# The first three rounds of a pipelined graph kernel in another order

**Profile.** How to read it: one execution, slowest core, us unless ns; L and a number is a source line. 1 busy time by engine, 2 the same in 40 slices (tenths; PEclk the granted TensorE clock), 3 DMA queues, 4 the chain that set the end, 5 groups by cost and what they waited for, 6 DMA issues and landing times.

```text
span 635.2 us, 10166 instructions
## 1 busy us (share of the span) xinstructions
PE 611.3 (96%) x2938; PEld 497.9 (78%) x2938; DVE 507.3 (80%) x1158; ACT 413.3 (65%) x780; POOL 369.7 (58%) x304
## 2 busy tenths in 40 slices
PE   6889899999999999999999999999999999999993
PEld 5668678888888888888888888888888888888882
DVE  4876879797988979788897978879788897967577
ACT  5856675847667585766758667585767758564551
POOL 1644463857656585665657666565765657564343
PEclk9999999999999999999999999999999999999997
DMA  8531222032232202222230231313023120000001
GB/s 284 190 100 67 83 84 84 18 103 81 66 99 83 99 17 84 98 66 99 79 103 17 83 99 66 99 44 124 30 83 96 69 99 0 17 0 1 18 1 50
DMA packets 37519, 47.28 MB, mean 74 GB/s; under 512 B 1504, under 2 KB 19040, under 8 KB 37504
## 3 DMA queue, kind: packets, MB, share of 16 engines
q1 hardware_dynamic: 37408, 47.00, 22.2%
q0 software_dynamic: 96, 0.10, 0.2%
HBM read 42.90 MB, written 4.19 MB: 74 GB/s over the span
## 4 chain that ended last, share of the span: by engine, by line
PE 90%; DVE 5%; ACT 2%; issue 1%; DMA 1%; POOL 0%; SPq 0%; POOLq 0%; DVEq 0%; ACTq 0%
PE ps_tok L1146 11%; PE ps_tok L1151 11%; PE ps_r L1024 6%; PE ps_r L1026 6%; PE ps_r L1025 6%; PE ps_z L1026 6%; PE ps_z L1024 6%; PE ps_z L1025 6%; PE ps_tok L1019 5%; PE ps_b L1024 3%; PE ps_b L1026 3%; PE ps_b L1025 3%; PE ps_b L1019 3%; PE ps_hn L1026 3%; PE ps_in L1025 3%; PE ps_in L1024 3%
## 5 line engine op out<-in xcount | busy, mean ns | idle before, releaser
L547 POOL TENSOR_TENSOR h_lo<-h,h_hi 128x512 fp32r<-128x512 f32 x64 | 82.8, 1294 | 110.8 <-ACT h_hi L575 110.8
L557 POOL TENSOR_TENSOR z_h<-z_gate,h 128x512 f32<-128x512 f32 x80 | 109.4, 1367 | 45.9 <-ACT z_gate L724 45.9
L575 ACT ACTIVATE tok_hi<-ps_tok 128x512 fp32r<-128x512 f32 x64 | 38.3, 599 | 105.9 <-PE ps_tok L1019 105.9
L1005 DVE SCALAR_TENSOR_TENSOR r_hn<-ps_hn,gru_bias,r_gate 128x512 f32<-128x512 f32 x80 | 60.0, 750 | 46.7 <-ACT r_gate L714 46.4
L1146 PE MATMUL ps_tok<-edges,tok_hi 128*128 (+1 forms) x320 | 87.9, 397 | 1.5 <-DVE tok_lo L740 1.4
L663 ACT ACTIVATE ps_in<-ps_in,gru_bias 128x512 f32<-128x512 f32 x80 | 52.7, 659 | 55.7 <-DVE ps_in L905 55.5
L1151 PE MATMUL ps_tok<-edges,tok_lo 128*128 (+1 forms) x320 | 87.6, 396 | 0.0
L497 POOL TENSOR_TENSOR adjt_lo<-adjt_in,adjt_hi 128x512 fp32r<-128x512 f32 x56 | 71.2, 1291 | 3.5 <-ACT adjt_hi L575 3.5
L1146 PEld LDWEIGHTS ps_tok<-edges,tok_hi 128*128 128x128 f32 x320 | 59.7, 188 | 16.1 <-DVE tok_lo L740 1.7
L1151 PEld LDWEIGHTS ps_tok<-edges,tok_lo 128*128 128x128 f32 x320 | 60.1, 188 | 14.5
L740 DVE TENSOR_TENSOR tok_lo<-ps_tok,tok_hi 128x512 fp32r<-128x512 f32 x64 | 44.3, 692 | 32.2 <-ACT tok_hi L575 30.1
(11 more groups left out here) (139 smaller groups left out, 1581.0 us busy)
## 6 DMA issues: line engine op xcount, KB each, us to landing
adjt_in<-in_adj_t_dram SPq DMA_DIRECT2D x14, 1024.0 KB, 5.1
adj_in<-in_adj_dram SPq DMA_DIRECT2D x14, 1024.0 KB, 5.4
xt_in<-in_x_t_dram SPq DMA_DIRECT2D x16, 256.0 KB, 2.6
x_in<-in_x_dram SPq DMA_DIRECT2D x16, 256.0 KB, 2.8
out_dram<-y_out SPq DMA_DIRECT2D x15, 256.0 KB, 2.3
adjt_in<-in_adj_t_dram SPq DMA_DIRECT2D x4, 256.0 KB, 5.8
adj_in<-in_adj_dram SPq DMA_DIRECT2D x4, 256.0 KB, 6.5
second_adjt<-in_adj_t_dram SPq DMA_DIRECT2D x1, 1024.0 KB, 7.9
```

Source lines behind the costliest of these rows:

```text
L547: nc.gpsimd.tensor_tensor(h_lo[new][:], h[new][:], raw(h_hi[new][:]), ALU.subtract).then_inc(s_h_lo, 1)
L557: nc.gpsimd.tensor_tensor(z_h[:], z_gate[:], h[own][:], ALU.mult).then_inc(s_zh, 1)
L575: return nc.scalar.activation(dst, src, ACT.Copy)
L1005: nc.vector.scalar_tensor_tensor(out=r_hn[:], in0=ps_hn[:], scalar=bhh_cols[:, 2:3], in1=r_gate[:], op0=ALU.add, op1=ALU.mult).then_inc(s_ ...
```

**Old kernel.**

- time, median of 3 runs: 637.23 us (637.15 to 637.76)
- profiled execution, its own time: 637.05 us
- its span: 635.2 us
- TensorE busy (PE): 611.3 us, 96%
- VectorE busy (DVE): 507.3 us, 80%
- ScalarE busy (ACT): 413.3 us, 65%
- GpSimd busy (POOL): 369.7 us, 58%
- PE's share of the chain that ended last: 90%

**Task.**

```python
def L0(x, adj, weight, bias):
    adj_norm = adj / (jnp.sum(adj, axis=-1, keepdims=True) + 1e-08)
    h_neigh = jnp.einsum('bnm,bmf->bnf', adj_norm, x)
    h_concat = jnp.concatenate([x, h_neigh], axis=-1)
    return relu(jnp.einsum('bnk,ko->bno', h_concat, weight) + bias)

def L1(x, adj, mask, weight, w_ih, w_hh, b_ih, b_hh):
    A = (adj != 0).astype(x.dtype)
    h = x
    for l in range(5):
        m = jnp.einsum('bnd,de->bne', h, weight[l])
        agg = jnp.einsum('bij,bid->bjd', A, m)
        gi, gh = agg @ w_ih.T + b_ih, h @ w_hh.T + b_hh   # thirds r, z, n of both
        r, z = sigmoid(i_r + h_r), sigmoid(i_z + h_z)
        n = tanh(i_n + r * h_n)
        h = (1 - z) * n + z * h
    return h * mask[..., None]

x = layernorm(x + L0(x, adj, ...))
x = layernorm(x + L1(x, adj, nodemask, ...))
```

**Patch.** It reorders the work of `first()` and of windows 0 to 2; from window 3 on the order is the one before. In `first()`: the transposed features are loaded, split and multiplied in two halves; the loads of `w0` and of three small tensors move to other queues and places; the split of the first products comes after adjacency blocks 0 and 1 instead of after 1 and 3; the neighbour sums wait block by block; row sums of blocks 2 and 3 are made by VectorE (`tensor_reduce`); the edge masks move behind the statistics and the norm. In the windows: the first state of young graphs is split straight from its PSUM bank (`ps_b[1]`), its float32 copy is made one slot later; new states are computed ahead of other VectorE work in window 1; `edges_of` of window 1 goes ahead of `r_hn`; row sums of graph 1 are spread; in window 0 the transposed state goes to `ps_b[1]`, and its product starts on the high part alone. Five warming transposes are left out. The diff, cut to its core:

```diff
-        WARM = 16
+        WARM = 11
...
+        def before_candidate(w, slot):
+            return (w.first, slot) in ((1, 4), (2, 0))
+        def turned_bank(w):
+            return ps_b[1] if w.leads() else ps_tok
...
-            load_xt(0)
+            for half in range(2):
+                ts = slice(half * 2 * P, (half + 1) * 2 * P)
+                sp.dma_start(xt_in[:, ts], xt[0][:, ts]).then_inc(s_first_xt[half], 16)
...
                 for half in range(2):
-                    for j in (2 * half, 2 * half + 1):
-                        act.wait_ge(s_first_adjt[j], 16)
-                        evacuate(adjt_hi[:, j, :], adjt_in[:, j, :]).then_inc(s_adjt_hi, 1)
-                    y_hi_of(half, half + 1)
-                for c in range(C):
-                    if c == C - 1:
-                        act.wait_ge(s_nsum, 1)
-                        evacuate(mean_t[:], ps_b[2][:]).then_inc(s_nsum_out, 1)
+                    ts = slice(half * 2 * P, (half + 1) * 2 * P)
+                    act.wait_ge(s_first_xt[half], 16)
+                    evacuate(xt_hi[:, ts], xt_in[:, ts]).then_inc(s_xt_hi if half else s_first_xt_hi, 1)
+                for j in range(C):
+                    act.wait_ge(s_first_adjt[j], 16)
+                    evacuate(adjt_hi[:, j, :], adjt_in[:, j, :]).then_inc(s_adjt_hi, 1)
+                    if j < 2:
+                        y_hi_of(j, j + 1)
+                for c in (0, 1):
                     act.wait_ge(s_first_adj[c], 16)
                     row_sum_of(c, adj_in)
+                act.wait_ge(s_nsum, 1)
+                evacuate(mean_t[:], ps_b[2][:]).then_inc(s_nsum_out, 1)
...
-                    if w.makes_parts() and slot == 0:
+                    if w.makes_parts() and slot == 0 and w.first > 1:
                         xt_hi_of_batch()
+                    if before_candidate(w, slot):
+                        agg_hi_of(slot)
                     if w.unit_before(slot):
                         act.wait_ge(s_npre, w.units(slot))
                         nc.scalar.activation(ps_in[:], ps_in[:], ACT.Tanh,
                                              bias=bih_cols[:, 2:3]).then_inc(s_n, 1)
+                    if slot == 0 and 1 <= w.first < 3:
+                        act.wait_ge(s_h0_lo, w.young(1, 1))
+                        evacuate(h[0][:], ps_b[1][:]).then_inc(s_h0, 1)
+                    if w.unit(slot) and not before_candidate(w, slot):
+                        agg_hi_of(slot)
+                    if slot == 0 and w.first == 1:
+                        xt_hi_of_batch()
...
-                            for c in (0, 1, 2):
-                                row_sum_of(c, second_adj)
+                            row_sum_of(0, second_adj)
...
                         if slot == 1 and w.leads():
+                            row_sum_of(2, second_adj)
                             mean_t_of_batch()
+                            row_sum_of(3, second_adj)
...
-                        if w.ramps():
-                            h0_of_batch()
...
+                    if slot == 4 and w.ramps():
+                        act.wait_ge(s_x1t, w.prepared(1, 1))
+                        evacuate(h_hi[0][:], ps_b[1][:]).then_inc(s_h0_hi, 1)
...
+                own_of(0)
+                for c in (2, 3):
+                    dve.wait_ge(s_first_adj[c], 16)
+                    nc.vector.tensor_reduce(row_sum[:, c:c + 1], adj_in[:, c, :], mybir.AxisListType.X,
+                                            ALU.add).then_inc(s_row_sum, 1)
+                own_of(1)
                 row_inverse(1)
...
-                product_low((0, 1))
+                product_low((0,))
+                first_edges((0, 1))
                 norm1(w)
-                product_low((2,))
+                first_edges((2, 3))
...
+                    if slot in (0, 2) and w.first == 1:
+                        new_state(slot)
...
+                    if slot == 0 and w.first == 1:
+                        xt_lo_of_batch()
...
+                    if slot == 1 and w.first == 1:
+                        edges_of(range(C))
                     if w.unit(slot):
                         dve.wait_ge(s_r, w.units(slot + 1))
                         nc.vector.scalar_tensor_tensor(out=r_hn[:], in0=ps_hn[:], scalar=bhh_cols[:, 2:3],
                                                        in1=r_gate[:], op0=ALU.add, op1=ALU.mult).then_inc(s_rhn, 1)
...
-                    if slot == 1 and w.first == 1:
-                        edges_of(range(C))
+                    if slot == 4 and w.first == 1:
+                        h0_lo_of(w.prepared(1, 1))
...
+                pe.wait_ge(s_first_xt_lo, 1)
+                own_products(0)
                 pe.wait_ge(s_xt_lo, 1)
-                own_products(0)
                 own_products(1)
-                pe.wait_ge(s_first_y, 1)
-                neighbour_sums((0, 1), 0)
-                pe.wait_ge(s_first_y, 2)
-                neighbour_sums((2, 3), 0).then_inc(s_nsum, 1)
+                for j in range(C):
+                    pe.wait_ge(s_adjt_hi, j + 1)
+                    if j in (0, 2):
+                        pe.wait_ge(s_first_y, j // 2 + 1)
+                    nc.tensor.matmul(ps_b[2][:], y_hi[:, j, :], adjt_hi[:, j, :], start=j == 0, stop=False)
+                    nc.tensor.matmul(ps_b[2][:], y_lo[:, j, :], adjt_hi[:, j, :], start=False, stop=False)
+                    pe.wait_ge(s_adjt_lo, j + 1)
+                    last = nc.tensor.matmul(ps_b[2][:], y_hi[:, j, :], adjt_lo[:, j, :], start=False, stop=j == C - 1)
...
-                            pe.wait_ge(s_tok_lo, w.turned(slot + 1))
+                            pe.wait_ge(s_tok_hi if w.leads() else s_tok_lo, w.turned(slot + 1))
...
+                        elif w.leads():
+                            pe.wait_ge(s_tok_lo, w.turned(slot + 1))
```

More of the change, by code:

```diff
@@ L304, in program @@
         s_w0 = sem("s_w0")
+        s_first_xt = [sem(f"s_first_xt{half}") for half in range(2)]
+        s_first_xt_hi = sem("s_first_xt_hi")
+        s_first_xt_lo = sem("s_first_xt_lo")
         s_first_adjt = [sem(f"s_first_adjt{j}") for j in range(C)]
@@ L423, in _ @@
             load_xt(1)
+            sp.dma_start(gru_bias[:], gru_b).then_inc(s_small, 16)
+            sp.dma_start(mask_cols[:], mask).then_inc(s_small, 16)
             sp.dma_start(second_adjt[:], adjt[1].rearrange("(c p) m -> p c m", p=P)).then_inc(s_second_adjt, 16)
@@ L534, in window @@
                             adjt_lo_of(3)
-                        if slot == 4:
+                        if slot == 4 and not w.ramps():
                             pool.wait_ge(s_x1_hi, w.prepared(1, 1))
@@ L568, in _ @@
         def _(act):
+            act.dma_start(w0_in[:].rearrange("p (k d) -> p k d", k=2),
+                          w0.rearrange("(k p) d -> p k d", p=P)).then_inc(s_w0, 16)
             act.wait_ge(s_const, 2)
@@ L621, in first @@
                 evacuate(h_hi[0][:], ps_b[2][:]).then_inc(s_h0_hi, 1)
+                act.wait_ge(s_second_adjt, 16)
+                for j in (0, 1):
+                    evacuate(adjt_hi[:, j, :], second_adjt[:, j, :]).then_inc(s_adjt_hi, 1)
+                y_hi_of(0, 3)
                 y_hi_of(1, 4)
[L623 to L628, removed]
             def window(w):
@@ L652, in h0_hi_of_batch, with agg_hi_of, x1_hi_of_batch, h0_parts_of_batch @@
                     evacuate(h_hi[0][:], h[0][:]).then_inc(s_h0_hi, 1)
-                if w.prepares():
+                def agg_hi_of(slot):
+                    act.wait_ge(s_agg, w.units(slot + 1))
+                    evacuate(agg_hi[:], ps_tok[:]).then_inc(s_agg_hi, 1)
+                def x1_hi_of_batch():
+                    act.wait_ge(s_x1, w.prepared(C, C))
+                    evacuate(tok_hi[:], x1[:].rearrange("p c d -> p (c d)")).then_inc(s_x1_hi, 1)
+                def h0_parts_of_batch():
+                    act.wait_ge(s_x1t, w.prepared(1, 1))
+                    evacuate(h_hi[0][:], ps_b[1][:]).then_inc(s_h0_hi, 1)
+                if w.prepares() and not w.ramps():
                     kept = act.snap(w.batch(-1) % KEPT)
@@ L674, in window @@
                         if slot == 0 and w.first == 0:
+                            for j in (2, 3):
+                                evacuate(adjt_hi[:, j, :], second_adjt[:, j, :]).then_inc(s_adjt_hi, 1)
+                            act.wait_ge(s_h0_lo, 1)
+                            evacuate(h[0][:], ps_b[2][:]).then_inc(s_h0, 1)
                             act.wait_ge(s_second_adj, 16)
-                            for c in (0, 1, 2):
-                                row_sum_of(c, second_adj)
+                            row_sum_of(0, second_adj)
                         if slot == 1 and w.first > 0:
@@ L694, in window @@
                         act.wait_ge(s_tok, v.turned(s + 1))
-                        evacuate(tok_hi[:], ps_tok[:]).then_inc(s_tok_hi, 1)
```

(124 more changed lines are left out.)

37 lines of the change are left out of this document (15 added, 22 removed).

**Predicted.** TensorE was taken as the bound from 90 us on, so only its earlier idle time could be won: 1.2 + 0.9 + 0.9 + 1.3 = 4.3 us, giving 632.9 us, range 631.2 to 635.4.

**Outcome.** Faster: a run takes 1.1% less time than it did.

The changed kernel takes 630.85 us (median of 4 runs, 630.33 to 631.32), against 637.48 us for the kernel before on the same chips: a ratio of 0.9892, 95% interval 0.9875 to 0.9909. It is 6.6 us faster where 4.3 us were forecast, just outside the range, whose lower end was 631.2 us. Against the 637.23 us that the forecast started from it is 6.4 us. The profiled execution took 631.32 us; its span is 6.0 us shorter than before, and it is these 6.0 us that the traces can divide up.

What follows compares the result with a forecast made beforehand.

Steps and rivals of the forecast that it cites:

- The bound: TensorE is busy all the time from 90 us on; only its idle time before can be won, and stays won.
- The start of window 1: First wait for a new state: first state's copy and xt_lo move behind it; 0.9 of 1.5 us counted as won.
- The start of window 2: First products and transpose of window 2: the forecast's sum held no term for this place.
- The preparation of graph 0: Stage before window 0: low part after block 0 ends a 2.1 us TensorE wait, kept only partly; 1.2 us won.
- Window 0: The 1.4 us wait for tok_lo shrinks by about 0.9 us, as the product starts on the high part.
- The edge masks: Second wait for a new state: masks (2.19 us), moved ahead of r_hn, partly fill VectorE's idle time; 1.3 of 1.4 us won.
- The slower rival: Moved work opens waits of its own, costing all 4.3 us and 1 us more: about 638.2 us; slower given 0.04.

**Why the prediction was right in direction and too small.**

**The bound.** The prediction said that TensorE is busy without a break from 90 us on, so that only idle time before that can be won, and that it stays won. It held: from 90 us on both traces show one wait only, 3.2 us near the end, and from the transpose of window 2 to the end they differ by 0.3 us (554.3 and 554.0 us).

**The main cause**, which it did not name, is how the first state of the young graph is handled at the end of windows 0 and 1, above all by ScalarE. Before, ScalarE copied `x1`, copied the first state and split that copy, and only then made the update gate `z_gate`, the feature split and the split of the product with the edges. Now the gate and the first state's split, straight from its PSUM bank, stand ahead, and the copies behind. The first state's high part is ready 0.9 us after TensorE begins the next unit instead of 1.5 and 1.7 us, and the product with the edges is split within 0.15 us of its shown end instead of 1.0 and 1.15 us behind it. TensorE no longer waits between the first product and the first transpose of windows 1 and 2, which won 1.95 and 1.6 us, 3.6 of the 6.0 us of span. With all of this handling put back, and nothing else, the ratio to the kernel before went from 0.9892 to 0.9952, which is 3.8 of the 6.6 us.

That run shows the worth of the piece, but not that each wait came about as before. In the kernel before, of the 3.6 us, 1.2 were waits for the first state's low part, 1.6 the wait for the new state in window 1 (this one needs `z_gate`) and 0.8 the wait for the edge product's low part in window 2. With the handling put back, 2.2 of the 3.2 us lost in these stretches were for the first state's low part, and only 0.7 stood ahead of the transposes. VectorE's order was changed there as well: the new state ahead of the features' low part in window 1, the edge product's split ahead of the candidate in window 2. The feature split alone, put back ahead of the new state, cost 0.3 us in its stretch. How the rest of the 2.4 us divides between the two engines' orders is not shown.

**The start of window 1**, forecast at 0.9 us, won 1.95. The wait was the right one, its size was not, and two steps failed. The prediction took the idle time of the wait rows as the ceiling (1.5 us, which was the second of the two waits; the first one showed 1.34). But a matmul's end is modelled: in a pipelined run they start every 0.23 us and each is shown 0.39 us long, so every wait hides about 0.17 us of idle in what is shown as busy. The stretch shows 4.43 us busy before and 4.03 after for the same work, and it held a second wait (0.21 us, for the first state's low part) that the sum left out. And the prediction took 0.6 us off for the next products' wait on the late `xt_lo`; the stretch behind it lost only 0.2 us.

**The start of window 2** was put at nothing: this is the largest failed step. Its waits before (0.66 us for the first state's low part, 0.54 us for the edge product's) were short ones, none of them among the three large rows that the prediction read; the change did to this window what it did to window 1, and it won 1.6 us. Just ahead of it, in window 1's last unit, a wait shown as 0.17 us went too (start to start 0.57 us, now 0.23), as the edge product's split now stands ahead of the candidate; that stretch won 0.4 us (9.61 us before, 9.21 now), and with the first state's handling put back it took 9.28 us, so the 0.4 us do not come from that handling. Together these are 2.0 us that no term of the sum held. They and the extra 1 us of window 1 outweigh the 1.2 us that failed to come from the preparation, and put the time below the range.

**The preparation of graph 0**, forecast at 1.2 us, won nothing that can be told from the scatter: the first product with the edges started at 21.06 us before and at 21.05 us after. With all of the preparation put back the kernel took 631.4 us, 0.6 us more by the medians and within the intervals of no difference, and that product started at 20.82 us. In four more traces with the new preparation it started at 20.97, 21.15, 20.45 and 20.47 us; in the last two the load that GpSimd's first split waits for landed 0.6 us earlier. The wait for the first products' low part, 2.1 us, did vanish, and inside the stage the reorder did win time: the neighbour mean's scaling starts at 14.15 instead of 14.68 us. But `rstd` is made by GpSimd behind two splits whose inputs are ready at 15.9 to 16.9 us, and these ended at 18.27 us (before 18.28); `var`, which it also needs, ran beside one of them and took 0.84 instead of 0.33 us, to 18.28 us (before 18.31). So rstd started at 18.37 instead of 18.39 us. The failed step is that the neighbour sums and the row sums were taken as what ends last; the splits of GpSimd ended as late. Letting rstd pass one of the splits did not help (632.0 us, the product at 21.16 us): rstd started at 17.87 us, but the norm then ran beside the other split, 1.72 instead of 1.12 us. A kernel with no split of GpSimd near this chain was not tried.

The Trainium skill, in "SBUF — State Buffer", section "Who interferes with whom", says that VectorE and GpSimd share a pair of ports, that whichever issues first holds it for its whole instruction while the other is fully blocked, and that `tensor_scalar`, which `var` and the norm are, is among VectorE's instructions that can take it. The trace agrees: in all eight traces `var` of this stage, 0.17 us long in windows 0 and 1, takes 0.33 to 0.86 us and ends within 0.05 us of GpSimd's split.

**Window 0**, forecast at 0.9 us, won 0.8: the product starts on the high part, and the 1.41 us wait is 0.69 us; this piece was not put back alone. **The edge masks**, forecast at 1.3 us, won 1.25, and 1.4 us were lost in the stretch when they alone were put back. VectorE had idled 1.40 us for the reset gate there, and the masks now fill that time. These two terms were right, each being a single piece of work read from a chain and set against idle time of its engine.

**The slower rival**, that moved work opens waits of its own, happened in small: the late `xt_lo` cost the 0.2 us named above, and in the preparation TensorE waited 0.8 us for the weights' load; whether that cost anything at the stage's end is not shown.

**What to carry to other kernels.**

Where TensorE waits for a result, follow the chain back through every engine that made it, and ask what that engine did just before: copies that are needed only a slot later belong behind the splits and gates that are needed now. An instruction that comes late is not for that the one waited for: at the start of window 2 the gate began 1.59 us late, and TensorE was waiting for two other results. When a piece is put back, compare its waits with the old ones too, and not only the time. Sum gains by laying the stretches between the same instructions side by side, not from the wait rows alone: short waits that no large row showed stood behind 2 of the 6 us here, and a pipelined matmul's shown length hides part of each wait. Time won ahead of a small VectorE instruction is worth nothing if it then meets a GpSimd instruction that ends at the old time.

**What the hardware showed beside this.**

With 11 warming transposes instead of 16, and the rest of the new preparation, TensorE's first matmuls of 256 columns started every 0.21 us instead of every 0.12 us. The changed kernel's timeline of PE:

```profile
5.32 0.42 PE L1110 MATMUL ps_b<-w_lo,xt_hi 128*128 128x256 f32 x1
5.54 0.42 PE L1111 MATMUL ps_b<-w_hi,xt_lo 128*128 128x256 f32 x1
```

and the kernel before:

```profile
6.16 0.28 PE L1025 MATMUL ps_b<-w_lo,xt_hi 128*128 128x256 f32 x1
6.28 0.28 PE L1026 MATMUL ps_b<-w_hi,xt_lo 128*128 128x256 f32 x1
```

As an estimate, 256 columns take 0.213 us at 1.2 GHz and 0.107 us at 2.4 GHz, so the slower spacing is that of the lower level, though the granted clock is shown as 1.00 for this stretch in both. The earlier start is not what makes it: with the preparation and its 16 transposes put back these matmuls began at 5.38 us and were 0.12 us apart, and in the run with rstd first, with 11, they began at 5.29 us and were 0.21 us apart. No run changed the number of transposes alone. The slower rate lasted to about 9.9 us, and the neighbour sums still ended about 1 us earlier than before.
